# Who makes the shifted products of GpSimd's first three convolutions, and when ScalarE makes them

## The edit

ScalarE makes 24 products, which is all 8 of each of the three blocks 4, 5 and 6. Ahead of its first exponential it makes 14 instead of 8: six before the values of block 0 are copied, then three, one and one, and three more after the copy of block 1's values. After each of the following units it makes two, until the 24 are made. The order of every other piece of work stays.

```diff
-PRODUCTS = 20
+PRODUCTS = 24
...
-                products(4)
+                products(6)
                 keep_values(0, mem.early_made(0))
-                products(2)
+                products(3)
                 keep_y(0)
                 products(1)
                 keep_features(0, mem.prep_of(0))
                 products(1)
                 keep_values(1, mem.early_made(1))
+                products(3)
                 for c in range(1, BLOCKS):
...
                     while done < tiles_until(c - 1):
                         exponential(done)
...
-                        products(2 if done <= 4 else 1)
+                        products(2)
```

## What the kernel has to compute

```python
def conv(x, kernel):                       # kernel 3 x 3 x 64
    k = kernel * mask                      # mask: 1, but 0 at the centre
    return depthwise_conv(x, k, padding="SAME") + x

def attention(x, kernel_f, kernel_g, kernel_h, gamma):
    xf = x.reshape(B, N, C)                # N = 56 * 56, C = 64
    f, g, h = xf @ kernel_f, xf @ kernel_g, xf @ kernel_h
    s = einsum('bnd,bmd->bnm', g, f)
    beta = softmax(s, axis=-1)
    o = einsum('bnm,bmc->bnc', beta, h)
    return gamma * o.reshape(x.shape) + x
```

## Baseline

| what | value |
|---|---|
| time, median of 3 runs | 458.01 us (456.37 to 521.13) |
| the profiled execution | 455.77 us |
| its span, slowest of 8 cores (core 0) | 453.4 us (cores 447.4 to 453.4) |
| granted TensorE clock, core 0 | 0.986 |
| PE busy | 422.0 us, 93% |
| DVE busy | 380.7 us, 84% |
| ACT busy | 352.7 us, 78% |
| POOL busy | 333.5 us, 74% |
| chain that ended last | PE 66%, DVE 14%, issue 8%, ACT 7%, POOL 3% |

### Profiler output for the unedited kernel

The page is one execution under the profiler, slowest core; times in us unless marked ns, Lnnn a source line. Parts: engine busy times, 40 slices in busy tenths (PEclk is TensorE's granted clock), DMA queues, the critical chain, the costliest instruction groups (busy, mean ns, idle before and its releaser), DMA issues.

```text
span 453.4 us, 9053 instructions; the slowest of 8 cores (447.4 to 453.4 us)
## 1 busy us (share of the span) xinstructions
PE 422.0 (93%) x3262; PEld 160.1 (35%) x3262; DVE 380.7 (84%) x503; ACT 352.7 (78%) x465; POOL 333.5 (74%) x259
## 2 busy tenths in 40 slices
PE   7798889979999999999999999999999999999991
PEld 3443443322333223323333233343443434343440
DVE  5656786999999799997999988789797979789983
ACT  4567657757786877776877777799999989999983
POOL 3857799898795997977979635176686767778882
PEclk9989989999999999999999999999999999999997
DMA  6300000002011021110110202001011111102101
GB/s 180 144 0 3 1 1 1 4 2 72 5 42 34 3 52 25 32 43 5 41 35 9 65 5 52 22 3 53 7 32 26 32 25 30 27 4 37 20 22 46
DMA packets 35410, 14.09 MB, mean 31 GB/s; under 512 B 30624, under 2 KB 35104, under 8 KB 35232
## 3 DMA queue, kind: packets, MB, share of 16 engines
q1 hardware_dynamic: 35360, 13.46, 12.2%
HBM read 6.92 MB, written 3.54 MB: 23 GB/s over the span
## 4 chain that ended last, share of the span: by engine, by line
PE 66%; DVE 14%; issue 8%; ACT 7%; POOL 3%; DMA 1%; SPq 0%; DVEq 0%; ACTq 0%; POOLq 0%
PE turn_ps L641 22%; PE turn_ps L648 21%; PE s_ps L605 7%; DVE acc_ps L1103 7%; PE s_ps L598 6%; ACT p L797 3%; PE acc_ps L500 2%; POOL y L1223 2%; PE turn_ps L500 1%; DVE acc_ps L1070 1%; DVE stack L979 1%; ACT o L810 1%; DVE y L966 1%; PE turn_ps L633 1%; PE turn_ps L629 1%
## 5 line engine op out<-in xcount | busy, mean ns | idle before, releaser
L797 ACT ACTIVATE p<-s_ps 128x896 f32<-128x896 f32 x336 | 295.7, 918 | 56.9 <-PE s_ps L605 50.6
L1103 DVE TENSOR_TENSOR acc_ps<-acc_ps,p 128x896 f32<-128x896 f32 x202 | 221.9, 1098 | 17.8 <-ACT p L797 1.1
L648 PE MATMUL turn_ps<-p,h 128*64 128x448 f32 x768 | 168.9, 555 | 0.0
L1238 POOL TENSOR_TENSOR acc_pool<-acc_pool,p 128x896 f32<-128x896 f32 x57 | 122.1, 2142 | 30.1 <-ACT p L797 29.1
L641 PE MATMUL turn_ps<-p,h 64*64 64x448 f32 x1152 | 133.2, 536 | 5.1 <-ACT o L810 4.6
L1223 POOL TENSOR_TENSOR y<-y,tap_out 128x448 f32<-128x448 f32 x70 | 84.8, 1211 | 13.5 <-ACT tap_out L829 7.3
L648 PEld LDWEIGHTS turn_ps<-p,h 128*64 128x64 f32 x768 | 45.5, 136 | 71.3 <-issue 70.3
L1238 POOL TENSOR_TENSOR acc_pool<-p 128x896 f32<-128x896 f32 x13 | 29.1, 2237 | 53.5 <-ACT p L797 53.5
L605 PE MATMUL s_ps<-fg 51*128 51x448 bf16 x384 | 58.0, 356 | 3.2 <-ACT p L797 2.4
L641 PEld LDWEIGHTS turn_ps<-p,h 64*64 64x64 f32 x1152 | 42.7, 133 | 42.7 <-issue 26.4
L598 PE MATMUL s_ps<-fg 51*64 51x448 bf16 x576 | 55.7, 353 | 0.6
(11 more groups left out here) (116 smaller groups left out, 309.6 us busy)
## 6 DMA issues: line engine op xcount, KB each, us to landing
rden<-rden_hop SPq DMA_DIRECT2D x26, 112.0 KB, 2.8
out<-out_block SPq DMA_DIRECT2D x13, 224.0 KB, 2.1
x<-in_x SPq DMA_DIRECT2D x1, 1682.0 KB, 11.5
x<-in_x SPq DMA_DIRECT2D x6, 232.0 KB, 6.3
fg<-stack SPq DMA_TRANSPOSE x52, 2.4
den_terms<-left_hop SPq DMA_DIRECT2D x26, 3.5 KB, 2.1
x<-in_x SPq DMA_DIRECT2D x1, 290.0 KB, 3.2
out<-out_block SPq DMA_DIRECT2D x2, 112.0 KB, 1.7
```

What stands on the lines that cost most here:

```text
L648: mm = pe.matmul(mem.o_of(a)[ch, 0:BP], mem.h[:, q, m, ch], mem.p[:, (a * FULL + m) % SLOTS, i, :], start=(m == 0), stop=False)
L797: act.activation(mem.p[:, n % SLOTS, :, :], mem.s_ps[:, u % 2, :, 0:BP], ACT.Exp)\
L1103: dve.tensor_tensor(to, before, tile, ALU.add).then_inc(s["dve_sums"], 1)
L1238: pool.tensor_tensor(mem.acc_pool[:, :, :], before, tile, ALU.add).then_inc(s["pool_sums"], 1)
```

## Measured

Faster: a run takes 0.88% less time than it did.

| | before | after |
|---|---|---|
| time, median (12 executions each) | 456.75 us | 453.14 us |
| lowest | 454.34 us | 452.31 us |
| ratio, 95% interval | | 0.9912 [0.9893, 0.9932] |
| profiled execution: time; spans of the cores | 455.77; 447.4 to 453.4 us | 453.16; 448.4 to 451.4 us |

The medians hold executions of 477.7 and 521.1 us before and one of 521.8 us after, the last with a granted clock of 0.81 to 0.86 on one die; the ratio leaves such executions out. By the medians the kernel is 3.6 us faster, by the ratio 0.9%.

A forecast was written before the change was run, and what follows sets the result against it. Up to 62 us a chain through all engines, last link GpSimd, was taken to set the time, from 82 us TensorE; savings 1.6 + 1.5 + 0.6 - 0.75, about 3 us, gave 455.0 us, range 451.5 to 458.5 us.

The forecast's parts named there:

- GpSimd starves and will run nearly without a gap: First block: GpSimd lacks products 2.94 us before 24.82 us; with 14 early, 1.35 us an addition, block 6 done near 44 us.
- ScalarE's six extra early products fit into its waits: Before the first exponential: ScalarE makes the six added products while it waits for TensorE; no loss entered in the sum.
- The wait of 1.59 us for block 6, and the slow matmuls after it, will go: 3.1 us: TensorE at 61.68 us: 1.59 us wait goes, plus slow matmuls, 1.05 us on the first group, about 0.5 on the second.
- One product less ahead of an exponential: 0.6 us: ScalarE's product at 47.46 us leaves the chain ahead of an exponential, saving another 0.6 us.
- VectorE's tap (one multiply-add of its own convolution) ahead of the first scores will slow from 0.67 to 1.45 us: 0.75 us lost: VectorE's tap at 21.82 us, ahead of the first scores, slows beside GpSimd's now unbroken additions: 0.75 us lost.
- From 82 us on TensorE sets the pace as before: After 82 us TensorE sets the pace as in the kernel before, so the saving made earlier is kept.
- The strongest way to end slower: VectorE, disturbed longer, delays the splits, and TensorE waits elsewhere: Later first scores lengthen TensorE's pause and slow stretch, and delayed splits make it wait elsewhere: 460 us.

## Review

### Why the prediction came out near the time, and for the wrong reason

The main cause of the measured outcome: in the kernel before, VectorE and GpSimd reach their first additions of block 1 (the second block of queries) nearly at once, in a tie on ten of 16 profiled cores (VectorE lost it on four), and both read two tiles in SBUF there, so that one stands until the other is done. Where GpSimd begins 0.09 us or more ahead, VectorE's addition takes 2.9 us instead of 1.07 us, TensorE stands 2.5 us before the matmuls that need VectorE's next work, and the core is 2 to 3.5 us later. With eight cores, 41 of 50 executions had a core whose span was over 452.5 us, and the slowest core is the time. The change lets GpSimd finish its convolutions early enough to disturb VectorE's backlog less, VectorE wins by 0.33 us or more, and of 88 core spans none was over 452.5 us. A single wait that puts GpSimd's addition behind VectorE's, in the kernel before and with no product moved, took 453.8 us, ratio to the kernel before 0.994 [0.992, 0.997]; the opposite wait in the changed kernel took 458.3 us, against 453.1 us without it. The change's own ratio is 0.991 [0.989, 0.993], and with the first wait added to it 0.995 [0.993, 0.997]: once the start is decided, the change brings nothing more that can be measured. By the ratios the wait alone brings about two thirds of the gain (0.57% of 0.88%). The intervals of the two meet, so whether the last third is real stays open. Candidates are a cost of the wait itself, and 0.3 to 0.6 us in the stretch of block 1 on the cores where VectorE won before too (29.2 to 29.4 instead of 29.7 to 29.8 us).

Point by point:

- *455.0 us, range 451.5 to 458.5, within 2%.* The time was 453.1 us. The forecast saving was 3 us, the measured one 3.6 us. The agreement is a coincidence of two different sums.
- *GpSimd starves and will run nearly without a gap.* Right. It was done with block 6 at 47.9 us on core 0, not at 44 us, because most of its additions took 1.4 to 1.65 us instead of 1.35 us; before the change it was 61.6 us.
- *ScalarE's six extra early products fit into its waits.* Not settled. The cores made their first scores at 20.2 to 22.9 us before and at 21.7 to 22.8 us after, which is within their spread.
- *The wait of 1.59 us for block 6, and the slow matmuls after it, will go: 3.1 us.* They went at that place, but the saving did not arrive. This is the step that failed: the forecast took the removed wait as a gain of the whole path. Beside GpSimd's unbroken additions VectorE's took longer (2.02 instead of 1.08 us on core 0), TensorE waited 2.39 us for the features of block 3 instead of 1.18 us (2.12 to 3.10 us on the eight cores), and the slow matmuls moved with the pause (eight of them took 2.23 us at 46.9 us). Block 0, from first scores to the matmuls on its left-over keys, took 56.2 us before, 55.4 us in a second profile of the same kernel, and 55.9 us after. Besides, the slow matmuls were there on only five of the eight cores before; on the other three the eight matmuls behind the wait took 1.22 us. These three are the cores where VectorE came to block 1 clearly ahead, so the place that the forecast named may share in making the tie, which no run tested.
- *One product less ahead of an exponential: 0.6 us.* No gain of that size shows in block 0 either.
- *VectorE's tap (one multiply-add of its own convolution) ahead of the first scores will slow from 0.67 to 1.45 us: 0.75 us lost.* It did not: it took 0.67 to 0.68 us on all eight cores, though on core 0 GpSimd was adding beside it. Why it was spared stays open.
- *From 82 us on TensorE sets the pace as before.* Missed. Behind 82 us, on the cores that lost the start, VectorE held TensorE up for 2.5 us. The trace of the kernel before had it: a wait of 2.49 us at 96.29 us on the slowest core, and 0.4 to 0.6 us on those where VectorE had won. Comparing the slowest core with its neighbours would have shown it.
- *The strongest way to end slower: VectorE, disturbed longer, delays the splits, and TensorE waits elsewhere.* The later splits and the waits elsewhere did happen; they cancelled the forecast gain in the first block and did not exceed it. Later first scores are not shown.

### What to carry to other kernels

When the time is that of the slowest of several cores that do the same work, compare the slowest core's timeline with a middle core's before costing any change: here a quarter of the core spans were over 452.5 us (99 of 400), and they set the time of 41 of 50 executions, which no average of busy times shows. Where VectorE and GpSimd both read two SBUF operands, look for instructions that take two to three times their usual duration (here 2.9 instead of 1.07 us), and fix the order of the two at the place where one of them is critical. A pause removed on one engine's path is only a gain if the engine that caused it does not slow another one while catching up.

### What the runs showed of the hardware

- The tie between VectorE's and GpSimd's first additions of block 1 is decided within a tenth of a microsecond. In the two profiled executions of the kernel before, GpSimd's record began 0.09 to 0.14 us ahead of VectorE's on four cores and VectorE lost on all of them; it began 0.02 to 0.05 us ahead on six, and there VectorE still ran in about 1.07 us and GpSimd was the one to wait (about 3.05 us). Within 0.05 us the starts in the records do not tell who came first.
- The same pause of TensorE, 2.5 us, was followed by full clock on one core and by a granted clock of 0.79 over 8 us on another, which cost 1.6 us more (33.34 against 31.76 us from the end of block 0 to that of block 1).
- A VectorE operation on only 128x8 elements with one SBUF input, 0.23 to 0.25 us at its shortest in the kernel before, took up to 0.76 us and ended 0.03 to 0.05 us after GpSimd's addition beside it on all 16 profiled cores.
